# Node passes of a two-layer graph network: moments by one aggregate per tile, and both residual sums of the second pass reading the PSUM bank

### What is the reference?

```python
N, IN = 50000, 256
def _layernorm(x, eps=1e-05):
    m = jnp.mean(x, axis=-1, keepdims=True)
    v = jnp.var(x, axis=-1, keepdims=True)
    return (x - m) / jnp.sqrt(v + eps)

def reference(x, src, dst, ...):
    h = jnp.maximum(_layernorm(x), 0.0)          # node pass 0: h, x + bias, and logits h @ (..)
    x = x + _L0_gnn_ref(h, edge_index, ...)      # 8 heads of 256, mean over heads, + bias
    h = jnp.maximum(_layernorm(x), 0.0)          # node pass 1: h, h @ [W | attention vectors], x + h
    x = x + _L1_gnn_ref(h, src, dst, ...)        # returns aggregated messages + h
    return x
```

### What does the change do?

In both passes the four small instructions that made a step's moments out of the half-row statistics become one `bn_aggr` for each of its five tiles, which writes mean and variance; the root and the scale read those. In pass 1 the sum with x is written back into the PSUM bank, and the sum with h reads the bank and writes the output buffer, once for each tile, one tile behind; the second sum now frees the bank for TensorE, the first still frees x for its next load, and the wait for the output buffer moves to the second sum.

```diff
--- before.py
+++ after.py
@@ -745,9 +745,7 @@
         s.ot = sb("out", [P, SL * B, s.OUT - s.lo])
         s.hT = sb("hT", [P, TURNS, S.KC, P])
         s.stats = sb("stats", [P, SL, B, 6])
-        s.halves = sb("halves", [P, SL, B, 2])
-        s.gap = sb("gap", [P, SL, B])
-        s.m2 = sb("m2", [P, SL, B])
+        s.mv = sb("mv", [P, SL, B, 2])
         s.std = sb("std", [P, SL, B])
         s.norm_by = sb("norm_by", [P, SL, 2, B])
         s.x_in = [sem(f"x_in{u}") for u in range(s.XS)]
@@ -857,8 +855,7 @@
         def root(step):
             k, t = step % SL, s.tiles(step)
             need(act, s.moments, step + 1)
-            act.activation(s.std[:, k, 0:t], s.m2[:, k, 0:t], ACT.Sqrt, bias=s.T.eps[:, 0:1],
-                           scale=1.0 / s.S.IN).then_inc(s.rooted, 1)
+            act.activation(s.std[:, k, 0:t], s.mv[:, k, 0:t, 1], ACT.Sqrt, bias=s.T.eps[:, 0:1]).then_inc(s.rooted, 1)
 
         def norm(step, t):
             if t == 0:
@@ -912,7 +909,7 @@
 
         def multiply(n):
             need(te, s.copied, n + 1)
-            need(te, s.emptied, n + 1 - s.GB)
+            need(te, s.evacuated, n + 1 - s.GB)
             for k in range(KC):
                 mm = nc.tensor.matmul(s.bank(n), s.hT[:, n % TURNS, k, :], s.R[:, k, :], start=k == 0, stop=k == KC - 1)
             mm.then_inc(s.multiplied, 1)
@@ -934,15 +931,10 @@
             v.bn_stats(s.stats[:, step % SL, t, :], s.xt[:, (step % s.XS) * B + t, :])
 
         def moments_of(step):
-            k, t = step % SL, s.tiles(step)
-            stats, gap, halves = s.stats[:, k, 0:t, :], s.gap[:, k, 0:t], s.halves[:, k, 0:t, :]
-            v.drain()
-            v.tensor_tensor(gap, stats[:, :, 1], stats[:, :, 4], ALU.subtract)
-            v.tensor_tensor(halves, stats[:, :, 1:3], stats[:, :, 4:6], ALU.add)
-            v.drain()
-            v.scalar_tensor_tensor(out=gap, in0=gap, scalar=IN / 4.0, in1=gap, op0=ALU.mult, op1=ALU.mult)
-            v.drain()
-            v.tensor_tensor(s.m2[:, k, 0:t], halves[:, :, 1], gap, ALU.add).then_inc(s.moments, 1)
+            v.drain()
+            for t in range(s.tiles(step)):
+                mm = v.bn_aggr(s.mv[:, step % SL, t, :], s.stats[:, step % SL, t, :])
+            mm.then_inc(s.moments, 1)
 
         def scales_of(step):
             k, t = step % SL, s.tiles(step)
@@ -950,14 +942,16 @@
             need(v, s.rooted, step + 1)
             v.reciprocal(s.norm_by[:, k, 0, 0:t], s.std[:, k, 0:t])
             v.drain()
-            v.scalar_tensor_tensor(out=s.norm_by[:, k, 1, 0:t], in0=s.halves[:, k, 0:t, 0], scalar=-0.5,
+            v.scalar_tensor_tensor(out=s.norm_by[:, k, 1, 0:t], in0=s.mv[:, k, 0:t, 0], scalar=-1.0,
                                    in1=s.norm_by[:, k, 0, 0:t], op0=ALU.mult, op1=ALU.mult).then_inc(s.scaled, 1)
 
-        def add_rows(step):
-
-            at = s.at(step, SL)
-            v.drain()
-            v.tensor_tensor(s.bt[:, at, :], s.bt[:, at, :], s.ht[:, at, :], ALU.add).then_inc(s.evacuated, s.tiles(step))
+        def add_rows(n):
+
+            need(v, s.emptied, n + 1)
+            if n % B == 0:
+                need(v, s.base_st[n // B % SL], 16 * s.visits(n // B, SL))
+            v.tensor_tensor(s.bt[:, s.spot(n), :], s.bank(n)[:, 0:IN], s.ht[:, s.spot(n), :],
+                            ALU.add).then_inc(s.evacuated, 1)
 
         def evacuate(n):
             step = n // B
@@ -968,12 +962,10 @@
                 v.tensor_tensor(s.bt[:, s.spot(n), :], s.bank(n)[:, 0:IN], s.bt[:, s.spot(n), :],
                                 ALU.add).then_inc(s.evacuated, 1)
                 return
-            if n % B == 0:
-                need(v, s.base_st[step % SL], 16 * s.visits(step, SL))
-            v.tensor_tensor(s.bt[:, s.spot(n), :], s.bank(n)[:, 0:IN],
+            v.tensor_tensor(s.bank(n)[:, 0:IN], s.bank(n)[:, 0:IN],
                             s.xt[:, (step % s.XS) * B + n % B, :], ALU.add).then_inc(s.emptied, 1)
-            if n and n % B == 0:
-                add_rows(step - 1)
+            if n:
+                add_rows(n - 1)
 
         for step in range(2):
             for t in range(B):
@@ -998,7 +990,7 @@
         for n in range(s.end - LAG, s.end):
             evacuate(n)
         if s.layer == 1:
-            add_rows(s.steps - 1)
+            add_rows(s.end - 1)
 
 
 def node_pass0(nc, S, T, x, logits, hx):
```

### Where does the old version spend its time?

The page is one execution under the profiler, slowest core; times in us unless marked ns, Lnnn a source line. Parts: engine busy times, 40 slices in busy tenths (PEclk is TensorE's granted clock), DMA queues, the critical chain, the costliest instruction groups (busy, mean ns, idle before and its releaser), DMA issues. The chain is left out here.

```text
span 3356.0 us, 55924 instructions
## 1 busy us (share of the span) xinstructions
PE 2653.7 (79%) x11735; PEld 2009.0 (60%) x11735; DVE 2712.3 (81%) x7084; ACT 1483.0 (44%) x3893; POOL 1961.0 (58%) x1885
## 2 busy tenths in 40 slices
PE   0059999978888871999999999999999963666663
PEld 0047777756666661877777777777777751332231
DVE  7688999868888886788877877878877857988885
ACT  0057777767777770333333333333333322443431
POOL 0044444457777752666666656666666655777775
PEclk9999999989999995999999999999999986887776
DMA  1158888778888871444444444444444454555554
GB/s 64 45 214 321 333 326 330 302 250 289 286 284 284 286 261 65 127 130 128 129 131 131 129 126 131 131 129 127 131 131 129 127 134 151 207 197 210 196 204 101
DMA packets 252645, 621.65 MB, mean 185 GB/s; under 512 B 55644, under 2 KB 160287, under 8 KB 241672
## 3 DMA queue, kind: packets, MB, share of 16 engines
q1 hardware_dynamic: 169784, 423.82, 34.3%
q0 software_dynamic: 82640, 195.60, 22.2%
HBM read 278.27 MB, written 366.47 MB: 192 GB/s over the span
## 5 line engine op out<-in xcount | busy, mean ns | idle before, releaser
L917 PE MATMUL psum<-r,n_hT 128*128 128x272 f32 (+1 forms) x3128 | 863.4, 399 | 104.4 <-ACT n_hT L877 96.3
L1722 DVE SCALAR_TENSOR_TENSOR e_out<-psum,e_wts,e_out 128x256 f32<-128x256 f32 x1372 | 658.3, 480 | 168.9 <-issue 102.7
L1514 PE MATMUL psum<-w_high,e_high 128*128 128x512 f32 x1568 | 688.4, 439 | 0.9 <-DVE e_low L1673 0.9
L917 PEld LDWEIGHTS psum<-r,n_hT 128*128 128x128 f32 x3128 | 542.4, 194 | 192.0 <-ACT n_hT L877 125.3
L1514 PE MATMUL psum<-w_high,e_low 128*128 128x512 f32 x1568 | 619.7, 395 | 0.0
L1514 PE MATMUL psum<-w_low,e_high 128*128 128x512 f32 x1568 | 618.2, 394 | 0.0
L852 POOL TENSOR_TENSOR n_h_base<-n_x,bias_b 128x1280 f32<-128x1280 f32 (+1 forms) x79 | 227.2, 2879 | 337.9 <-DMA hx<-n_h_base 247.3
L1429 POOL DMA_INDIRECT heads<-e_fx,e_heads_at x196 | 197.0, 1005 | 337.8 <-DVE e_fx L1695 285.6
L1514 PEld LDWEIGHTS psum<-w_high,e_low 128*128 128x128 f32 x1568 | 295.2, 188 | 68.3
L877 ACT ACTIVATE n_hT<-psum 128x256 f32<-128x256 f32 x782 | 299.9, 383 | 63.4 <-PE psum L909 58.0
L1514 PEld LDWEIGHTS psum<-w_low,e_high 128*128 128x128 f32 x1568 | 297.3, 190 | 48.9
(11 more groups left out here) (435 smaller groups left out, 5198.5 us busy)
## 6 DMA issues: line engine op xcount, KB each, us to landing
hx<-n_h_base SPq DMA_DIRECT2D x78, 1280.0 KB, 5.6
f<-n_out SPq DMA_DIRECT2D x78, 660.0 KB
n_x<-in_x_dram SPq DMA_DIRECT2D x78, 640.0 KB, 4.1
n_x<-hx SPq DMA_DIRECT2D x78, 640.0 KB, 5.6
out_dram<-n_base SPq DMA_DIRECT2D x78, 640.0 KB
ulist<-e_fx SPq DMA_DIRECT2D x28, 896.0 KB, 4.0
flist<-e_fx SPq DMA_DIRECT2D x28, 896.0 KB, 4.4
ulist<-e_h POOLq DMA_DIRECT2D x28, 896.0 KB, 7.3
```

Source lines behind the costliest of these rows:

```text
L917: mm = nc.tensor.matmul(s.bank(n), s.hT[:, n % TURNS, k, :], s.R[:, k, :], start=k == 0, stop=k == KC - 1)
L1514: mm = nc.tensor.matmul(T.psum[:, u, :], d[:, k % 2, c, :], w[:, c, u * BANK:(u + 1) * BANK], start=c == 0 and n == 0, stop=c == KC - 1 an ...
L1722: mm = v.scalar_tensor_tensor(out=mine, in0=T.psum[:, h // PER, (h % PER) * S.C0:(h % PER + 1) * S.C0], scalar=w[:, h:h + 1], in1=mine, op ...
```

### How fast was the old version?

| what | value |
|---|---|
| runs, us | 3364.4, 3358.04, 3362.73 |
| profiled execution | 3357.59 us, span 3356.0 us |
| busy over the span: PE, DVE, ACT, POOL | 2653.7, 2712.3, 1483.0, 1961.0 us |
| pass 0, 390 to 490 us: PE, DVE, ACT, POOL busy | 96.82, 91.02, 79.85, 48.45 us of 100 |
| the same: granted clock, DMA share | 1.00, 0.89 |
| pass 1, 1000 to 1100 us: PE, DVE, ACT, POOL busy | 85.34, 87.03, 78.54, 75.04 us of 100 |
| the same: granted clock, DMA share | 0.97, 0.86 |
| root's waits for the moments, 350 to 600 and 750 to 1230 us | 29.7 and 92.6 us |
| first and last emptying of a bank in pass 1 | 704.7 and 1252.3 us |

### What was predicted before the run?

VectorE's program order was taken to bound pass 1, and TensorE pass 0 after the change. About -12 us in pass 1 and -7 us in pass 0 gave a likeliest 3344 us, range 3324 to 3374.

### Did it help?

Change in run time: -2.3%.

The kernel after the change takes 3285.85 us (median; 3283.53 to 3287.69) against 3362.36 us in the same comparison: ratio 0.9774, 95% interval 0.9757 to 0.9791, or 76.5 us less. The forecast was 3344 us with a range of 3324 to 3374 us: the direction held, the size did not.

What follows compares the result with a forecast made beforehand.

Steps and rivals of the forecast that it cites:

- the bound on pass 0: Pass 0: TensorE, busy 96.8 of 100 us, then bounds, so at most 3% of 480 us; about -7 us forecast.
- the gathers' time: Pass 1: GpSimd's gathers were taken as unchanged, ending at 1237.5 us, 17 us ahead of the pass.
- VectorE's step in pass 1: Pass 1: about -0.15 us on a step of 6.63 us, over 78 steps, -12 us.
- The mechanism: Pass 0: the moments' first small instruction took 1235 ns instead of 169, standing still while GpSimd adds the bias.
- Only the scale is still held: Pass 0: part of the hold will move to the scale, which still reads two tiles from SBUF.
- Its case for a slower kernel: Sums into PSUM take 0.1 us more, aggregates show 0.18 us each: +0.9 us a step, about 3385 us; slower 0.20.
- the covered wait of 0.40 us: Pass 1: two second sums between moments and ScalarE's first taking of a bank cover VectorE's wait of 0.40 us a step.
- The second sums: Pass 1: one instruction of 1.49 us becomes five sums on the bank, 1.70 against 1.50, +0.2 us a step.
- The moments: Pass 1: 0.64 us before, about 0.6 with five aggregates and a drain, so nothing changes.
- a drain behind the aggregates: Pass 1: counted with five aggregates, 0.10 us each shown in a row, in the moments' estimate of about 0.6 us.
- The feared extra cost of a sum written into PSUM: Pass 1, in the slower case: a sum written into PSUM takes 0.1 us more.
- the ceiling: Pass 1: no more than about 17 us can be won unless GpSimd's gathers become faster too.

### Why was the prediction right in direction and four times too small?

The main cause of the 76.5 us is one effect in two places: VectorE's instructions with two operands in SBUF and GpSimd's work hold each other up, and of these instructions the change left one in a step, the small one that makes the scale. Pass 0 ended 41.2 us earlier, and the gathers of pass 1 (GpSimd's 392 indirect DMAs, which fetch logits) took 19.0 us less from the first to the last; the remaining 15.7 us are VectorE's shorter step in pass 1, as far as the gathers let it show. The forecast was 19 us: 7 in pass 0, and 12 in pass 1 with the gathers as they were. Two of its steps failed, the bound on pass 0 and the gathers' time, which it left unchanged; a third, VectorE's step in pass 1, was sized too small.

**Pass 0: forecast 7 us, measured 41.** The mechanism was named: the first small instruction of the moments took 1235 ns on average because GpSimd's addition of the bias held it. With that addition left out (and the bias with it) and the old moments kept, it took 168 ns, the first gather behind the pass started 44.3 us earlier and the kernel took 48.7 us less than before, so the hold alone accounts for the gain, and fewer instructions and drains are not needed for it. The step that failed is the bound, "TensorE, busy 96.8 of 100 us, then bounds, so 3% of 480 us is the most". Two things were wrong in it. The stretch from 390 to 490 us was the best of the pass; the others had TensorE busy 83.9, 94.5, 95.5 and 88.7 us. And a busy share is not a rate: in the same stretch TensorE's matmul records rose from 496 to 528, by 6.5%, while its busy time rose by 3.2%. What should have been read was the period: at 30 records a step (six for each of five tiles) that is 16.5 steps in the best 100 us and 17.6 after the change, and before it ScalarE waited 29.7 us in 250 for the moments.

How the hold looks in the middle of the pass, in the kernel before, on VectorE and on GpSimd (timelines: start us, us):

```profile
508.47 1.56 DVE L940 TENSOR_TENSOR n_gap<-n_stats 128x5 f32<-128x5 f32 x1
```

```profile
507.11 2.90 POOL L852 TENSOR_TENSOR n_h_base<-n_x,bias_b 128x1280 f32<-128x1280 f32 x1 [3.47 <-DMA hx<-n_h_base]
```

The small instruction ends at 510.03 us, the addition at 510.01 us.

Nor did the forecast look at the beginning of the pass. There GpSimd adds six steps in a row, in one group of 17.09 us. Timeline of the kernel before, VectorE:

```profile
188.99 2.69 DVE L943 SCALAR_TENSOR_TENSOR n_gap<-n_gap 128x5 f32<-128x5 f32 x1
191.76 2.76 DVE L945 TENSOR_TENSOR n_m<-n_halves,n_gap 128x5 f32<-128x5 f32 x1
194.88 0.19 DVE L951 RECIPROCAL n_norm_by<-n_std 128x5 f32<-128x5 f32 x1 [0.37 <-ACT n_std L860]
195.15 2.20 DVE L953 SCALAR_TENSOR_TENSOR n_norm_by<-n_halves,n_norm_by 128x5 f32<-128x5 f32 x1
197.27 1.72 DVE L934 BATCH_NORM_STATS2 n_stats<-n_x 128x6 f32<-128x256 f32 x5
199.06 1.15 DVE L940 TENSOR_TENSOR n_gap<-n_stats 128x5 f32<-128x5 f32 x1
200.13 2.92 DVE L941 TENSOR_TENSOR n_halves<-n_stats 128x10 f32<-128x10 f32 x1
```

and of GpSimd:

```profile
185.94 17.09 POOL L852 TENSOR_TENSOR n_h_base<-n_x,bias_b 128x1280 f32<-128x1280 f32 x6 [90.59 <-DMA n_x<-in_x_dram]
```

Six additions in 17.09 us end every 2.85 us, the last five at about 191.6, 194.5, 197.3, 200.2 and 203.0 us. The held instructions end at 191.68, 194.52, 197.35, 200.21 and 203.05 us: each waits for the addition that is running. Statistics (one operand) and the reciprocal do not wait. In the kernel after, the aggregates in the same place:

```profile
186.91 0.45 DVE L936 BATCH_NORM_AGGREGATE n_mv<-n_stats 128x2 f32<-128x6 f32 x5
...
191.24 2.55 DVE L945 SCALAR_TENSOR_TENSOR n_norm_by<-n_mv,n_norm_by 128x5 f32<-128x5 f32 x1
```

Only the scale is still held, as the forecast had said. The first bank is emptied at 195.6 us instead of 207.3, which is 11.7 of the 41.2 us. By the Trainium skill, "SBUF — State Buffer", section "Who interferes with whom", a VectorE instruction with two SBUF inputs contends with a GpSimd instruction that reads SBUF, under an exclusive lock, and one with at most one SBUF input, outside the two-port modes, does not. The trace agrees in both halves, with the 2.85 us grid above and the aggregates' 0.45 us.

**Pass 1, VectorE's step: forecast 0.15 us less, measured 0.85 (6.63 to 5.78).** The forecast's own terms, 0.40 us of wait covered against 0.2 us more for the sums, come to 0.20 us and not 0.15, or 16 us in 78 steps and not 12. (Its case for a slower kernel does not add up either: 70 us more, less the 31 covered and 7 of pass 0, is about 3395 us, not 3385.) Of the terms, the covered wait of 0.40 us was right, and 0.08 us came with it, since the next sum now starts 0.09 us after the scale's start and not 0.17. The second sums were put at +0.2 us and cost nothing: a pair of sums on a bank shows 0.65 us, five pairs 3.27 us (3.4 taken), against 3.28 for the old order (five first sums and the long one), in which the drain ahead of the long sum cost 0.18 us (0.1 taken). The moments were put at no change and gave 0.28 us: five independent aggregates start every 0.07 us (0.10 taken), and the two drains between the old instructions go, with which a start came 0.24 us after the last and not 0.08; I had also added a drain behind the aggregates that is not there. The rest, 0.08 us, is at the statistics. The feared extra cost of a sum written into PSUM is not there: 417 ns on average against 421 into SBUF.

**The gathers in pass 1: the ceiling is right, but taking their time as given failed.** The forecast said that no more than 17 us could be won there unless the gathers became faster too, and counted nothing for that. They did become faster, by 19.0 us, and 15.7 us came from their distance to the end, so pass 1 gave 34.7 us; VectorE's 78 steps of 0.85 us would have been 66. The gathers bound it: with the last 56 of them left out the kernel took 3254.95 us, 30.9 us less than after the change. What the forecast did not do is ask whether the change makes the gathers faster, although the gathers' own row showed a median of 997 ns and a maximum of 2072. The 392 gathers kept GpSimd busy for 411.6 us in all before the change and 392.5 after it, which is the same 19 us.

**The halves together.** The aggregates alone, with the old sums, gave 10.0 us and the new sums alone, with the old moments, 29.4 us; together they gave 76.5. With the aggregates alone pass 0 won its 42 us, but the long sum of 1280 columns stayed, the step of 6.35 us fell in with the gathers, in most steps one of them stood still for 1.1 us (69 of 392 took over 1.3 us, against 18 before), and they took 592.9 us instead of 544.1. That the sum's two SBUF operands are part of it shows in a run in which the second sum went tile by tile, but read both operands from SBUF: 8.9 us more than with one from PSUM, with gathers of 1.02 us instead of 1.00. So of the 19.0 us the gathers won, about 7 hang on the operand once the sum is cut up, and the other 12 came with the cutting and spreading alone. How the length and the place of a hold share those was not taken apart: a single sum for a whole step that reads the banks was not tried.

### What carries over to other kernels?

When a small VectorE instruction shows a maximum far above its median while GpSimd is at work, look at when it ends: ends that fall on GpSimd's ends are a hold, and an instruction with one SBUF operand in its place (an aggregate, or a sum with one operand from PSUM) escapes it. Bound the gain by steps per microsecond in every stretch of the pass, not by the busy share of the next engine in the best one. And where two engines hold each other up, judge parts of a change together: a faster period can fall in with the other engine's and lose what it won (here 48.8 us of gathers against 42 us of pass 0).

### What did the runs show of the hardware?

- A gather issued by GpSimd is held as well: one that starts 0.2 us after a VectorE sum of 1280 columns with both operands in SBUF took 2.14 us instead of 1.00, and ended 0.87 us after the sum. With sums of 256 columns, one operand of each from PSUM, the longest of 392 took 1.17 us.
- Two periods can lock. At 850 to 870 us of the span the gathers ran five to a VectorE step of 6.63 us and four to a step of 6.35 us (over the whole pass 4.8 and 4.2), so that a 4% faster step made them 9% slower in all (544.1 to 592.9 us).
- Five `bn_aggr` of 128x6 in a row take 0.45 us from the first start to the last end, where one alone took 0.18 us.
- A VectorE sum of 256 columns in place in PSUM takes 0.42 us and shows 0.33 us in a row of them, as one that writes SBUF.
